# Attention and mixture-of-experts layer on one core: query products on VectorE, a second output bank, and a new order of loads and gates

## The chip, the cores and the metric

The kernel runs on one core of one Trainium2 chip, in one launch. The metric is the device time of one execution in microseconds, as the median of several runs; beside it stands one profiled execution, from which all rows below come. A core has TensorE (PE in the rows, its weight loads as PEld), VectorE (DVE), ScalarE (ACT), GpSimd (POOL) and SyncE (SP, which only starts transfers here). Each engine works through its own queue in order and waits on semaphores for the others.

## The reference

x has shape (4, 2048, 256), float32. With xn = layernorm(x), the result is x + attention(xn) + experts(xn). Attention is linear, with 16 heads of 16 dimensions:

```python
q = elu(xn @ Wq.T + bq) + 1;  k = elu(xn @ Wk.T + bk) + 1;  v = xn @ Wv.T + bv
kv = einsum('bthd,bthe->bhde', k, v)
denom = einsum('bthd,bhd->bth', q, k.sum(axis=1))
num = einsum('bthd,bhde->bthe', q, kv)
attention = (num / clip(denom, 1e-6))  @ Wo.T + bo
```

The experts are eight two-layer networks 256 → 512 → 256 with relu. Each token goes to the two experts with the largest gate values xn @ Wg, weighted by their softmax shares.

## The kernel before

**Tiles.** The 8192 tokens are 16 groups (GROUPS) of 512, each of 4 tiles of 128 tokens. A tile has one slot of the main loop, TT = 64. Four groups (GB) make a sequence. The gates work on units of 8 tiles (UT), UNITS = 8. A float32 product on TensorE is three float32r passes over a high and a low part (HI·HI, HI·LO, LO·HI); the helper `product` (its matmul is line 1079) issues them. So every operand is split: ScalarE copies the HI part, VectorE subtracts for the LO part (`leading_xn`/`rest_of_xn`, `leading_q`/`rest_of_q`).

**The slots.** Every engine runs the same loop over 94 slots (SLOTS), and what it issues in a slot, and in which order, is written out by hand. In slots 0 to 63 TensorE computes keys and queries of tile `at` (ps_k, ps_q), ScalarE and VectorE turn them into features (kf, qf: `key` L581/L753, `query` L759), and `sums` (L1110) accumulates k·xn for the sequence three slots later. Once per group a new x tile group is normalized: VectorE takes statistics (`tile_stats` L717) and seven small operations (`moments` L723), GpSimd the inverse deviation and shift (`inverse_deviation` L418), ScalarE the result xa (`normalize`, L571).

**Attention, one sequence later.** When a sequence's sums are there, each of its groups g gets its steps at fixed slots, given by `attention(x, first)` (slot 16 + first + 4g): at WEIGH = 7 the queries are multiplied by the key sums (`weigh`: weighed, 128x1024), at SCALE = 9 `denominators` (L863) reduces, clips and inverts them and `scale` multiplies the queries by the inverses; at TURN = 11 TensorE transposes them (`turn_queries`), at SPLIT = 12 ScalarE and VectorE split them into qs, at PROJECT = 13 and 14 `output_projection` (L1168) writes ps_o for the two pairs of tiles, and one slot later `add_attention` (L879) adds ps_o to the residual xr. For groups 0 to 11 `weigh` and `scale` run on GpSimd (L466, L474), for groups 12 to 15 on VectorE (L885, L892). The second of a pair waits for the add of the first, because there is one bank ps_o. Slots 64 to 93 hold only this attention tail.

**Gates and sends.** In the 8 slots after a unit's tiles, VectorE finds the top two experts (`top_values`, `top_experts`, `choose`; L788 makes `chosen`), TensorE ranks the tokens within their experts (`ranks` L1148), VectorE turns ranks into slots (`slots` L807), and GpSimd sends the rows of xa by indirect DMAs into `rows_by_expert` (`send` L493, L505). ScalarE's buffers of xa come free when the sends have landed. After the last unit VectorE makes tables of the expert and the row of each block (`tables` L923).

**Experts.** In the main loop the first-layer weights w1 are split and stored to DRAM (`store_w1`). After the slots come 71 blocks (BLOCKS) of 256 gathered rows. SP loads the rows (`load_rows` L389) and 1 MB of split weights (`load_w1` L383, two buffers w1b), TensorE turns the rows (ps_x), runs the first layer in two halves u of the 512 hidden columns (`first_layer`, ps_h; FU = 2) and the second (`second_layer`, ps_y), and GpSimd adds the weighted rows to the output by an indirect DMA (L542).

**The start.** SP starts x(0), x(1), Wk, Wg, Wq, the biases, x(2), Wv and Wo in this order. The layernorm's mean is folded into the projections' weights: VectorE adds a bias row to `staged`, ScalarE copies its HI part to wkq, VectorE makes the LO part. GpSimd makes constants for routing (`route_consts`, the last is token_id, L441); TensorE waits for them before its first key product, VectorE before its loop.

## Time and profile before

| | |
|---|---|
| runs | 932.57, 933.17, 935.87 us (median 933.17) |
| profiled execution | 932.0 us, span 930.3 us, mean granted TensorE clock 0.911 |
| TensorE busy | 777.7 us (84%) |
| VectorE busy | 455.8 us (49%) |
| GpSimd busy | 441.5 us (47%) |
| ScalarE busy | 373.9 us (40%) |
| moved by DMA | 175.31 MB, mean 188 GB/s |

The span falls into the start (0 to 25 us), the main loop (to about 347), the tail of attention (to about 454) and the experts. The busy shares are means over these; what limits a stage is read from that stage alone. In a row of the timeline the last bracket tells how long the engine had been idle before the instruction and what released it.

### The profile page before, as it was taken

What the parts mean: (1) busy time and instruction counts of PE and PEld (TensorE: products, weight loads), DVE (VectorE), ACT (ScalarE), POOL (GpSimd) and SP (SyncE); (2) the same over time, 40 slices, a digit from 0 to 9 for tenths busy, and PEclk for the clock granted to TensorE, in tenths of its full rate; (3) what the DMA queues carried; (4) which work ended last, traced back from release to release, by engine and by line L of the source; (5) the groups of instructions that cost most, each with busy time, mean ns of one, the idle gap of its engine ahead of it and who ended that gap; (6) DMA issues with size and microseconds to landing.
All of it is one profiled execution on the core that took longest, in us unless ns stands there. A gap on an engine that the chain in (4) does not pass through costs nothing.

```text
span 930.3 us, 18655 instructions
## 1 busy us (share of the span) xinstructions
PE 777.7 (84%) x5580; PEld 722.6 (78%) x5581; DVE 455.8 (49%) x1233; ACT 373.9 (40%) x858; POOL 441.5 (47%) x380
## 2 busy tenths in 40 slices
PE   2878568887888795577599999999999999999992
PEld 1767457676777583456499999999998999999992
DVE  4677386767676656654143343333433333333330
ACT  3776455344544440000044444434433433434440
POOL 3137767373657364700025364554535463544544
PEclk8999789798979887776599999999999999999997
DMA  4346435353535242422479899898989998998983
GB/s 150 122 150 202 151 127 197 117 184 115 201 120 187 90 172 69 147 82 91 149 243 259 257 254 253 228 258 232 255 251 227 261 256 224 264 254 228 268 203 40
DMA packets 65488, 175.31 MB, mean 188 GB/s; under 512 B 8994, under 2 KB 32548, under 8 KB 56356
## 3 DMA queue, kind: packets, MB, share of 16 engines
q1 hardware_dynamic: 31620, 128.68, 40.3%
q0 software_dynamic: 27168, 37.70, 21.5%
q10 hardware_dynamic: 6656, 8.39, 3.0%
q8 instruction: 22, 0.36, 0.2%
q14 instruction: 22, 0.18, 0.1%
HBM read 120.28 MB, written 54.46 MB: 188 GB/s over the span
## 4 chain that ended last, share of the span: by engine, by line
PE 54%; DMA 13%; DVE 12%; issue 7%; ACT 6%; POOL 4%; POOLq 1%; SPq 0%; ACTq 0%; DVEq 0%
PE ps_h L1079 17%; PE ps_y L1079 15%; DMA w1b<-w_split 8%; PE ps_o L1079 8%; DMA out<-ys,token_u 4%; POOL rows_by_expert L505 3%; PE ps_x L1235 3%; PE ps_q L1079 3%; PE ps_o L1175 2%; PE ps_g L1118 2%; ACT xa L571 2%; PE ps_k L1079 2%; DVE qs L877 2%; PE ps_t L1090 1%; DVE xr L883 1%
## 5 line engine op out<-in xcount | busy, mean ns | idle before, releaser
L542 POOL DMA_INDIRECT out<-ys,token_u x142 | 221.5, 1560 | 309.3 <-ACT ys L693 144.7
L1079 PE MATMUL ps_h<-xgs,w1b 128*128 128x256 f32 x1704 | 233.4, 286 | 13.0 <-DMA w1b<-w_split 11.1
L1079 PE MATMUL ps_y<-w2s,hts 128*128 x1704 | 227.1, 282 | 0.1
L1079 PEld LDWEIGHTS ps_h<-xgs,w1b 128*128 128x128 f32 x1704 | 212.0, 190 | 16.7 <-issue 10.1
L1079 PEld LDWEIGHTS ps_y<-w2s,hts 128*128 128x128 f32 x1704 | 213.5, 188 | 0.3 <-issue 0.3
L1055 DVE SCALAR_TENSOR_TENSOR hts<-ps_h,hts 128x512 fp32r<-128x512 f32 x142 | 98.2, 692 | 153.7 <-ACT hts L687 153.7
L505 POOL DMA_INDIRECT rows_by_expert<-xa,slot_u x124 | 123.4, 995 | 91.8 <-DVE slot_u L831 58.4
L687 ACT ACTIVATE hts<-ps_h 128x512 fp32r<-128x512 f32 x142 | 85.0, 598 | 118.3 <-PE ps_h L1079 118.3
L1079 PE MATMUL ps_k<-wkq,xns 128*128 128x264 f32 x384 | 69.7, 319 | 50.4 <-DVE kf L756 32.9
L1079 PEld LDWEIGHTS ps_k<-wkq,xns 128*128 128x128 f32 x384 | 56.2, 200 | 64.6 <-DVE kf L756 40.7
L1050 DVE TENSOR_TENSOR xgs<-ps_x,xgs 128x512 fp32r<-128x512 f32 x71 | 49.1, 692 | 86.2 <-ACT xgs L682 86.2
L693 ACT ACTIVATE ys<-ps_y,factor 128x256 f32<-128x256 f32 x142 | 59.5, 470 | 65.1 <-PE ps_y L1079 52.3
L682 ACT CAST xgs<-ps_x 128x512 fp32r<-128x512 f32 x71 | 41.7, 587 | 103.8 <-PE ps_x L1235 103.6
L1079 PE MATMUL ps_o<-ms,qs 128*128 128x256 f32 x384 | 83.0, 367 | 0.0
L1079 PE MATMUL ps_q<-wkq,xns 128*128 128x256 f32 x384 | 64.4, 308 | 21.4 <-DVE qf L761 21.1
L1079 PEld LDWEIGHTS ps_q<-wkq,xns 128*128 128x128 f32 x384 | 54.9, 206 | 27.2 <-DVE qf L761 27.2
L1079 PEld LDWEIGHTS ps_o<-ms,qs 128*128 128x128 f32 x384 | 67.2, 253 | 10.8 <-issue 6.2
L1118 PE MATMUL ps_g<-xa,kf 128*128 128x257 f32 x256 | 72.6, 410 | 0.0
L1175 PE MATMUL ps_o<-bo_both,ones_two 2*128 2x256 f32 x64 | 29.3, 458 | 32.8 <-DVE qs L877 19.6
L756 DVE SCALAR_TENSOR_TENSOR kf<-ps_k,kf 128x256 f32<-128x256 f32 x64 | 26.9, 420 | 58.5 <-ACT kf L588 58.5
L584 ACT ACTIVATE kf<-ps_k 128x256 f32<-128x256 f32 x64 | 24.5, 383 | 76.1 <-PE ps_k L1079 75.3
L1118 PEld LDWEIGHTS ps_g<-xa,kf 128*128 128x128 f32 x256 | 47.6, 205 | 4.6
(152 smaller groups left out, 812.9 us busy)
## 6 DMA issues: line engine op xcount, KB each, us to landing
w1b<-w_split SPq DMA_DIRECT2D x71, 1024.0 KB, 6.7
xg<-rows_by_expert SPq DMA_DIRECT2D x71, 266.0 KB, 5.0
xt<-in_L_attn_x SPq DMA_DIRECT2D x16, 512.0 KB, 3.6
wraw<-in_L_ffn_W ACTq DMA_DIRECT2D x32, 256.0 KB, 3.7
w_split<-w1p SPq DMA_DIRECT2D x16, 512.0 KB, 3.5
xr<-in_L_attn_x SPq DMA_DIRECT2D x16, 512.0 KB, 4.4
out<-xr SPq DMA_DIRECT2D x16, 512.0 KB, 2.6
out<-ys,token_u POOLq DMA_INDIRECT x142, 5.7
```

The costliest lines, as they stand in the source:

```text
L505: pool.indirect_dma_start(pairs_dram, bass.IndirectOffsetOnAxis(ap=index, axis=0), xa[:, (2 * w + t // TILES) % XRING, t % TILES, :], None ...
L542: pool.indirect_dma_start(out_tokens, bass.IndirectOffsetOnAxis(ap=token_u[:, k, s:s + 1], axis=0), ys[:, k, s], None, compute_op=ALU.add) ...
L682: nc.scalar.copy(xgs[:, k % 2, HI], ps_x[:, k % 2]).then_inc(xg_hi, 1)
L687: nc.scalar.activation(hts[:, k % 2, HI, 2 * u:2 * u + 2], ps_h[:, k % 2, u], ACT.Relu).then_inc(h_hi, 1)
L693: nc.scalar.activation(ys[:, k, s], ps_y[:, k % 2, s], ACT.Copy, scale=factor[:, k, s:s + 1]).then_inc(y_scaled, 1)
L756: nc.vector.scalar_tensor_tensor(out=kf[:, i % TILES], in0=ps_k[:, 0:C], scalar=1.0, in1=kf[:, i % TILES], op0=ALU.add, op1=ALU.max).then_ ...
L1050: nc.vector.tensor_tensor(xgs[:, k % 2, LO], ps_x[:, k % 2], xgs[:, k % 2, HI].bitcast(F32), ALU.subtract).then_inc(xg_split, 1)
L1055: nc.vector.scalar_tensor_tensor(out=hts[:, k % 2, LO, 2 * u:2 * u + 2], in0=ps_h[:, k % 2, u], scalar=0.0, in1=hts[:, k % 2, HI, 2 * u:2 ...
L1079: ins = nc.tensor.matmul(out, stationary(s_), moving(m_), start=first and i == 0, stop=last and i == len(PASSES) - 1)
L1118: ins = nc.tensor.matmul(ps_g[:, h, 0:C + 1], kf[:, t, h * P:(h + 1) * P], xa[:, n % XRING, t, 0:C + 1], start=u == 0, stop=u == NT - 1)
L1175: nc.tensor.matmul(ps_o[:, a_], ones_two[:, :], bo_both[:, :], start=True, stop=False)
L1235: ins = nc.tensor.transpose(ps_x[:, k % 2, h, s * P:(s + 1) * P], xg[:, k % 2, s, h * P:(h + 1) * P], ident[:, :])
```

## The change

- **Start.** SP starts x(0), Wg and the biases, then x(1) and x(2); Wk and Wq are started by ScalarE's queue, ahead of its other loads. ScalarE makes the HI part of the first tokens ahead of that of the weights, and VectorE the LO part likewise; the statistics of x(1) follow the weights. The wait for the route constants moves to `sums(0)` and `ranks` on TensorE and to `top_values` on VectorE.
- **Moments** go from VectorE to GpSimd, as eight small operations per group in `inverse_deviation`; the statistics get a second buffer.
- **Query products.** `weigh` and `scale` of all groups run on VectorE, behind `query`. The reduction follows `weigh` directly; clipping and inverting (`invert`) stay at SCALE, ahead of `scale`.
- **Gates.** `top_values`, `top_experts` and `choose` come behind `query` in a slot instead of behind `key`. The last unit has all three in its slot 0, `ranks` in slot 1, `slots` and `tables` in slot 2, and its sends from slot 2 on.
- **Second output bank.** For groups 12 to 15 the second pair of `output_projection` uses the bank ps_q, and the waits for the adds are loosened to match.
- **First-layer weights** are stored and loaded in two halves by hidden columns, each with its own semaphore. Half 0 is loaded ahead of the gathered rows, half 1 behind them; each waits until the same half of the block before last has been read.

```diff
...
-    w1_dram = nc.dram_tensor("w1_split", (E, P, HALVES, 2, F), F32, kind="Internal").ap()
+    w1_dram = nc.dram_tensor("w1_split", (E, FU, P, HALVES, 2, BLOCK), F32, kind="Internal").ap()
...
+        def out_bank(g, pair):
+            if g >= GROUPS - GB and pair == 1:
+                return ps_q[:, :].rearrange("p (a c) -> p a c", c=C)
+            return ps_o[:, :, :]
...
             load_x(0)
-            load_x(1)
-            sp.dma_start(staged[:, :, 0:C], rows(wk)).then_inc(proj_raw, 16)
             sp.dma_start(staged[:, :, C:KG], rows(wg)).then_inc(proj_raw, 16)
-            sp.dma_start(staged[:, :, KG:KG + C], rows(wq)).then_inc(proj_raw, 16)
...
+            load_x(1)
             load_x(2)
...
-                sp.dma_start(w1_dram[e][:, h], w1p[:, :, :].bitcast(F32)).then_inc(w1_stored, 16)
+                for u in range(FU):
+                    sp.dma_start(w1_dram[e, u][:, h], w1p[:, :, u * BLOCK:(u + 1) * BLOCK].bitcast(F32)).then_inc(w1_stored, 16)
...
+            def load_w1(b, k, u, e):
+                wait(sp, h_ready, FU * (b - 2) + u + 1)
+                sp.dma_start(w1b[:, k % 2, u].bitcast(F32), w1_dram[bass.ds(e, 1), u].rearrange("a p h i f -> (a p) h i f")
+                             ).then_inc(w1_in[k % 2][u], 16)
...
-                    load_rows(STEP * p + k, k)
-                    load_w1(STEP * p + k, k)
+                    load_w1(b, k, 0, e)
+                    load_rows(b, k)
+                    load_w1(b, k, 1, e)
...
+                mean, spread = stats[:, k, :, 1::3], stats[:, k, :, 2::3]
+                pool.wait_ge(stats_ready, TILES * (n + 1))
+                pool.tensor_tensor(msum[:, :], mean[:, :, 0], mean[:, :, 1], ALU.add).then_inc(m_step, 1)
...
+                pool.tensor_tensor(var_eps[:, :], msq[:, :], qsum[:, :], ALU.add).then_inc(var_ready, 1)
...
-                g = attention(at, WEIGH)
-                if g is not None and g < GROUPS - GB:
-                    weigh(g)
-                g = attention(at, SCALE)
-                if g is not None and g < GROUPS - GB:
-                    scale(g)
...
+                if w == UNITS - 1:
+                    if 2 <= u:
+                        send(w, u - 2, 6)
+                elif w is not None and u >= 3:
                     send(w, u - 3, 6)
...
+            act.dma_start(staged[:, :, 0:C], rows(wk)).then_inc(proj_raw, 16)
+            act.dma_start(staged[:, :, KG:KG + C], rows(wq)).then_inc(proj_raw, 16)
             load_ffn(0)
             load_ffn(1)
             normalize(0, 0)
             normalize(0, 2)
+            leading_xn(0)
             act.wait_ge(proj_made, 1)
...
             def weigh(g):
...
+                dve.wait_ge(q_weighed, g + 1)
+                wait(dve, den_inverted, g)
+                nc.vector.tensor_reduce(out=den[:, :, :], in_=weighed[:, :, :].rearrange("p t (h d) -> p t h d", d=D),
+                                        axis=AX.X, op=ALU.add).then_inc(den_summed, 1)
...
-                if w is not None and u == 3:
+                if w is not None and u == (3 if w < UNITS - 1 else 2):
                     slots(w)
                     if w == UNITS - 1:
                         tables()
+                if w == UNITS - 1 and u == 0:
+                    top_values(w)
+                    top_experts(w)
+                    choose(w)
...
-                g = attention(at, SCALE)
-                if g is not None:
-                    denominators(g)
...
                 if at < TT:
                     query(at)
+                if w is not None and w < UNITS - 1:
+                    if u == 0:
+                        top_values(w)
+                    if u == 1:
+                        top_experts(w)
+                        choose(w)
                 g = attention(at, WEIGH)
-                if g is not None and g >= GROUPS - GB:
+                if g is not None:
                     weigh(g)
                 g = attention(at, SCALE)
-                if g is not None and g >= GROUPS - GB:
+                if g is not None:
+                    invert(g)
                     scale(g)
...
-                wait(pe, o_added, 2 * g + pair)
+                wait(pe, o_added, 2 * g + pair - (1 if g > GROUPS - GB or (g == GROUPS - GB and pair) else 0))
+                bank = out_bank(g, pair)
...
-            pe.wait_ge(route_consts, ROUTE_CONSTS)
...
-                    pe.wait_ge(w1_in[k % 2], 16 * (2 * p + k // 2 + 1))
+                pe.wait_ge(w1_in[k % 2][u], 16 * (2 * p + k // 2 + 1))
...
```

## Rows read from the trace of the kernel before

**Rows 1.** Stretches: length; busy (count) PE, PEld, DVE, ACT, POOL; clock, DMA share, GB/s.

```profile
250.00:300.00 50.00, 43.18 (x264) 37.32 (x264) 35.61 (x110) 23.77 (x66) 31.77 (x29) 0.90 0.46 155
...
420.00:454.00 34.00, 22.92 (x90) 18.33 (x88) 11.56 (x16) 2.24 (x4) 0.00 (x0) 0.60 0.18 69
...
500.00:550.00 50.00, 50.00 (x426) 50.00 (x425) 19.90 (x41) 21.05 (x41) 26.26 (x18) 1.00 0.96 260
```

**Rows 2.** Timeline, start: start, us, engine, line, operation, out<-in, [idle before <-releaser].

```profile
8.38 0.20 POOL L426 TENSOR_TENSOR shift<-minus_mean,rstd 128x4 f32<-128x4 f32 x1
...
19.51 2.07 ACT L571 ACTIVATE xa<-xt,shift,rstd 128x256 f32<-128x256 f32 x4 [2.04 <-POOL shift L426]
...
22.47 1.66 PE L1079 MATMUL ps_k<-wkq,xns 128*128 128x264 f32 x6 [8.66 <-POOL token_id L441]
...
24.17 0.38 ACT L584 ACTIVATE kf<-ps_k 128x256 f32<-128x256 f32 x1 [2.07 <-PE ps_k L1079]
```

**Rows 3.** Timeline, the first unit's sends and the buffer that they free.

```profile
60.70 1.69 POOL L505 DMA_INDIRECT rows_by_expert<-xa,front_u  x1 [10.70 <-DVE front_u L834]
...
101.19 2.07 ACT L571 ACTIVATE xa<-xt,shift,rstd 128x256 f32<-128x256 f32 x4 [10.77 <-DMA rows_by_expert<-xa,slot_u]
```

**Rows 4.** Timeline, main loop: gates on VectorE, and first key products of three groups.

```profile
82.14 0.36 DVE L788 TENSOR_TENSOR chosen<-expert_iota,gidx_f 128x64 bf16<-128x64 f32 x2
...
172.06 2.35 POOL L471 TENSOR_TENSOR weighed<-qf,ksum 128x1024 f32<-128x1024 f32 x1
172.08 2.56 DVE L788 TENSOR_TENSOR chosen<-expert_iota,gidx_f 128x64 bf16<-128x64 f32 x2
...
237.21 1.07 PE L1079 MATMUL ps_k<-wkq,xns 128*128 128x264 f32 x6
...
255.96 1.09 PE L1079 MATMUL ps_k<-wkq,xns 128*128 128x264 f32 x6
...
281.67 0.96 PE L1079 MATMUL ps_k<-wkq,xns 128*128 128x264 f32 x6 [1.34 <-issue]
```

**Rows 5.** Groups by line and form: busy us, mean ns | idle before, releaser.

```profile
L471 POOL TENSOR_TENSOR weighed<-qf,ksum 128x1024 f32<-128x1024 f32 x12 | 28.4, 2365 | 0.9 <-issue 0.8
L478 POOL TENSOR_TENSOR qf<-qf,inv 128x1024 f32<-128x1024 f32 x12 | 26.0, 2168 | 26.2 <-DVE inv L872 26.1
...
L866 DVE TENSOR_REDUCE den<-weighed 128x64 f32<-128x1024 f32 x16 | 19.3, 1208 | 0.0
...
L889 DVE TENSOR_TENSOR weighed<-qf,ksum 128x1024 f32<-128x1024 f32 x4 | 4.9, 1216 | 0.0
L895 DVE TENSOR_TENSOR qf<-qf,inv 128x1024 f32<-128x1024 f32 x4 | 4.9, 1221 | 0.1
```

**Rows 6.** Timeline, transition: last unit's gates, tables, first projection behind them.

```profile
354.67 5.10 DVE L788 TENSOR_TENSOR chosen<-expert_iota,gidx_f 128x64 bf16<-128x64 f32 x2
...
370.38 0.16 DVE L935 TENSOR_TENSOR pairs_f<-slot_base,region_base 128x8 f32<-128x8 f32 x1
...
378.96 0.57 PE L1175 MATMUL ps_o<-bo_both,ones_two 2*128 2x256 f32 x1 [8.52 <-DVE qs L877]
```

**Rows 7.** Timeline, tail: reduction, and the two kinds of wait ahead of output_projection.

```profile
428.89 1.21 DVE L866 TENSOR_REDUCE den<-weighed 128x64 f32<-128x1024 f32 x1
429.03 0.41 PE L1175 MATMUL ps_o<-bo_both,ones_two 2*128 2x256 f32 x1 [2.25 <-DVE qs L877]
...
434.05 0.55 PE L1175 MATMUL ps_o<-bo_both,ones_two 2*128 2x256 f32 x1 [0.94 <-DVE xr L883]
```

**Rows 8.** Waits over the span: waited-for us in total, times, longest.

```profile
PE ps_h L1079 <- DMA w1b<-w_split: 11.1, 12, 3.0
```

**Rows 9.** Timeline, the first expert block's first-layer products.

```profile
460.01 2.90 PE L1079 MATMUL ps_h<-xgs,w1b 128*128 128x256 f32 x12 [2.98 <-DMA w1b<-w_split]
```

**Rows 10.** Transfers: count, KB each, median us from issue to landing.

```profile
w1b<-w_split SPq DMA_DIRECT2D x71, 1024.0 KB, 6.7
...
xt<-in_L_attn_x SPq DMA_DIRECT2D x16, 512.0 KB, 3.6
```

More of the change, by code:

```diff
@@ L180, in block_kernel @@
         f = ExitStack()
-        w1b = sb(f, "w1b", [P, 2, HALVES, 2, F], F32R)
+        w1b = sb(f, "w1b", [P, 2, FU, HALVES, 2, BLOCK], F32R)
         xg = sb(f, "xg", [P, 2, SUB, ROW])
@@ L244, in block_kernel @@
         t_step, table_ready = sem("t_step"), sem("table_ready")
-        w1_in, xg_in = [sem("w1_in0"), sem("w1_in1")], [sem("xg_in0"), sem("xg_in1")]
+        w1_in, xg_in = [[sem(f"w1_in{k}{u}") for u in range(FU)] for k in range(2)], [sem("xg_in0"), sem("xg_in1")]
         xg_turned, xg_hi, xg_split = sem("xg_turned"), sem("xg_hi"), sem("xg_split")
@@ L519, in _ @@
                     name_tokens(w)
-                if w is not None and u >= 3:
+                if w == UNITS - 1:
+                    if 2 <= u:
+                        send(w, u - 2, 6)
+                elif w is not None and u >= 3:
                     send(w, u - 3, 6)
-                elif 0 <= at // UT - 2 < UNITS and u == 0:
+                if 0 <= at // UT - 2 < UNITS - 1 and u == 0:
                     send(at // UT - 2, 5, 6)
@@ L559, in leading_ffn @@
                 if kind < HALVES:
-                    wait(act, w1_stored, 16 * (HALVES * e + kind))
+                    wait(act, w1_stored, 16 * FU * (HALVES * e + kind))
                 nc.scalar.copy(chunk_parts(c)[HI], wraw[:, c % 2]).then_inc(ffn_hi, 1)
@@ L655, in _ @@
                     leading_q(g)
-                if w is not None and u == 1:
+                if w is not None and u == (1 if w < UNITS - 1 else 0):
                     gate_exp(w)
@@ L882, in add_attention @@
                 part = xr[:, g % 2, 2 * pair:2 * pair + 2]
-                nc.vector.tensor_tensor(part, ps_o[:, :, :], part, ALU.add).then_inc(o_added, 1)
-            def weigh(g):
-                dve.wait_ge(q_ready, TILES * (g + 1))
-                dve.wait_ge(ksum_copied, g // GB + 1)
-                wait(dve, den_summed, g)
-                nc.vector.tensor_tensor(weighed[:, :, :], qf[:, g % QRING], ksum[:, :].unsqueeze(1).to_broadcast([P, TILES, C]),
-                                        ALU.mult).then_inc(q_weighed, 1)
-            def scale(g):
-                dve.wait_ge(den_inverted, g + 1)
-                by_dim = qf[:, g % QRING].rearrange("p t (h d) -> p t h d", d=D)
-                nc.vector.tensor_tensor(by_dim, by_dim, inv[:, :, :].unsqueeze(3).to_broadcast([P, TILES, HEADS, D]),
-                                        ALU.mult).then_inc(q_scaled, 1)
-            def first_moments(n):
-                tile_stats(n, range(TILES))
-                moments(n)
-            first_moments(0)
+                nc.vector.tensor_tensor(part, out_bank(g, pair), part, ALU.add).then_inc(o_added, 1)
+            tile_stats(0, range(TILES))
             dve.wait_ge(proj_raw, 48)
@@ L1006, in _ @@
                         tile_stats(n + 2, range(TILES - 1, TILES))
-                        moments(n + 2)
                     if t == 3 and n + 3 < GROUPS:
@@ L1014, in _ @@
                     key(at)
-                if w is not None and u == 0:
-                    top_values(w)
-                if w is not None and u == 1:
-                    top_experts(w)
-                    choose(w)
                 g = attention(at, SPLIT)
@@ L1213, in _ @@
                     by_output(s)
-                if w is not None and u == 2:
+                if w is not None and u == (2 if w < UNITS - 1 else 1):
                     ranks(w)
```

89 lines of the change are left out of this document (41 added, 48 removed).

## The prediction

> **What bounds the kernel now.** I read the busy time by stretch first [rows 1], then the timeline of the start, of one main-loop group and of the tail, and the waits last. Three stages with different limits show. In the main loop (250 to 300 us) TensorE is busy for 43 of 50 us, with VectorE, GpSimd and ScalarE all between 24 and 36 us: nobody is full, so the time goes in handing work on. In the attention tail (420 to 454 us) no engine passes 23 of 34 us and the granted clock is 0.60: a chain of dependent steps. In the feed-forward part (500 to 550 us) TensorE is busy all 50 us at clock 1.00, and the DMA engines are at 0.96 as well. Whatever the change does for VectorE or GpSimd is worth something in the first two stages only; in the third only the weight loads count. The profiled execution took 932.0 us (span 930.3), and the median of the three runs is 933.17; I sum against 932.0 and add 1.2 at the end.
>
> **A. The start.** TensorE's first key product begins at 22.47 after 8.66 us of waiting for a route constant that GpSimd makes (token_id) [rows 2]. The change takes that wait off the start (it moves to sums(0), three slots later, when the constants have long been there). What is late next: ScalarE. Its first key activation, at 24.17, stands behind normalize(1), which began at 19.51 after a wait for GpSimd's shift [rows 2]. In the new order shift(1) comes later still: x(1) is started behind the weights, its statistics behind the LO copy of the weights, and its moments are now small GpSimd operations. One such operation takes 0.20 (the shift at 8.38 [rows 2]); eight are added per group, 1.6 us. Earlier weights (the two big ones start from ScalarE's own queue, so x(0) and they no longer stand one behind the other) offset this. I take the first key activation at about 22.9, which is **-1.3**. Bounds: -6.5 if normalize(1) is not late (8.66 less the 2.07 that ScalarE waits at 24.17), and +1 if it is later by what its added operations cost without any gain.
>
> **B. The first unit's sends.** GpSimd's queue starts the first unit's scatter DMAs at 60.70, and the last to land releases ScalarE's buffer at 101.19, where it has waited 10.77 [rows 3]. Between them two groups' inverse_deviation run on the same queue, each now eight operations of 0.20 longer: 2 x 1.6 = 3.2. Against it, choose and the slots of the unit are ready a little earlier or later by their new place behind the query, and VectorE is rid of the seven moments operations; I take 1.4 back. **+1.8**, bounds -1 (the sends start earlier and nothing is added) and +5 (each small operation also waits for its predecessor, half as much again).
>
> **C. Slots 20 to 63.** Here GpSimd multiplies the queries by the key sums and the inverses, twelve times each at 2.37 and 2.17 us; the same products on VectorE take 1.22 each (four groups do so already) [rows 5]. While such a GpSimd product runs, VectorE's gates stand still: the same `chosen` operations take 0.36 at 82.14, where GpSimd multiplies nothing, and 2.56 at 172.08, beside the GpSimd product of 172.06 [rows 4]. The cost shows in the period: the group from 237.21 to 255.96 took 18.75, and the next, which has the gates of a unit, 25.71 (to 281.67) [rows 4]. The excess is 6.96 and there are five such groups. After the change GpSimd has no large product beside the gates, and the gates no longer stand between key and query on VectorE. Added per group on VectorE: 2 x 1.22 = 2.44 (the reduction, 1.21, is there already [rows 5]), less the seven small operations of the moments. VectorE is busy 35.6 of 50 us [rows 1], so the 2.44 finds room unless it lands before a key or query; both stand behind query in the order. I take half of the excess as recovered, 5 x 3.5 = 17.5, and 2.5 for the groups without gates: **-20**. Bounds: -30 (most of the excess) and -8 (the excess is gates plus a lower clock after the gaps, which stay).
>
> The Trainium skill has a rule that bears on this ("SBUF — State Buffer", section "Who interferes with whom"): a VectorE instruction with two SBUF inputs and a GpSimd instruction that reads SBUF exclude each other for a whole instruction. The 2.56 against 0.36 agrees. It also speaks against the change: the new VectorE products have two SBUF inputs and would hold off GpSimd's new small operations for 1.22 each; by it A and B would each be a microsecond or so worse, inside their bounds.
>
> **D. Transition and tail.** The last unit's gates begin one slot earlier, all at once, and its slots and tables one slot earlier. Today its `chosen` takes 5.10 at 354.67, the tables run at 370.38, and output_projection of group 10 waits 8.52 for the query split that stands behind them on VectorE, until 378.96 [rows 6]. I take 4.9 of the 8.52 as gone (the 5.10 falls back to 0.36, as it did at 82.14; the tables still stand there): -4.9. In the last groups output_projection waits 0.94 for the add that frees the only output bank [rows 7]; the second bank removes this wait, four times: -3.8. But the reduction (1.21 at 428.89) now follows its product directly, ahead of the rest of the query split for which TensorE waits 2.25 at 429.03 [rows 7]: about +1.2 in three of these groups, +3.6. Sum **-5.1**, taken as -5; bounds -10 (only gains) and 0 (the split wait takes all).
>
> **E. Feed-forward.** Per block 1 MB of first-layer weights goes over the SP queue (6.7 us to landing), and TensorE waits for it 12 times, 11.1 us in all, the longest 3.0 [rows 8, 10], at the first block [rows 9]. Now each half is released when the block before last has read that half, and each half is waited for where it is used. Nominal length of a block: 426 matmuls in 50 us [rows 1] at 52 per block (24 + 24 + 4 transposes) is 6.1 us. A half of first layer is about a fifth of that, so each gets two to three microseconds more lead, against a longest wait of 3.0. The later waits (8.1) go. At the first block the gathered rows start behind half 0, and their own turning and splitting fill most of the 3.0: -0.3. **-8.4**, bounds -11.1 (all waits) and 0.
>
> **Sum:** -1.3 + 1.8 - 20 - 5 - 8.4 = -32.9; 932.0 - 32.9 = 899.1, with the 1.2 of the median 900.3. I forecast **900**.
>
> **The rivals.**
> R1, VectorE becomes the bound of the main loop. The two products (2.44), less the moments (seven small operations, each taken like the 0.16 of 370.38 [rows 6], 1.1), are 1.3 net per group; if they land in the path in each of the eleven groups that reach this step inside the loop, 15 us come back: 915. For it: VectorE is the second busiest engine [rows 1]. Against: its queue has them behind query, and nobody waits for them for two slots. Chance 0.17.
> R2, the feed-forward part stays bound by transfers: the DMA share is 0.96 [rows 1], so a half released earlier may just land later in the same traffic; E is then -0.3 and the time 908. Chance 0.15.
> R3, the clock follows. The tail runs at 0.60 [rows 1]; with fewer gaps it could run at the upper level (2.4 GHz) more often. TensorE's 22.9 busy us of that stretch at 0.60 would be about 15.3 at 0.90, the level of the main loop: -7.6, over the two such stretches between 379 and 454 -15: 885. Chance 0.10.
> R4, slower: the halves go one after the other. 512 KB from x take 3.6 to land [rows 10]; if two halves of the same size on one queue do not overlap, a block needs 7.2 us of transfer, against the 6.1 + 11.1/71 = 6.26 it takes now: +0.94 x 71 = 67. With A to D (-24.5) that is 976. It decides for the stage from 6.26 us per pair of halves, and for the whole kernel from 6.26 + 24.5/71 = 6.6. Against it: today's 1 MB takes 6.7, less than twice 3.6, and the transfers of consecutive blocks overlap already, since 6.7 exceeds a block. Chance 0.06. The Trainium skill speaks for this one ("DMA: Bandwidth & Descriptors", section "Measured (HBM→SBUF, 128 partitions, SWDGE, issued from GpSimd)"): it asks for DMAs of at least 1 MiB, which today's loads are and the halves are not. No run here shows yet what two halves cost beside each other.
>
> **How the numbers follow.** Forecast 0.50, R1 0.17, R2 0.15, R3 0.10, R4 0.06, and 0.02 for anything else. The terms' bounds would add up only if all went one way; C is the widest, -30 to -8, so the forecast's own range is that of C alone, 890 to 912. The range takes in R2, R1 up to 7 us above its time, and R3 down to 7 us below its own: **878 to 922**. What this kernel's measurement can tell from no change is about 0.5%, 4.7 us: 928.5 to 937.8. R1 together with a poor C would fall there, 0.04. Faster 0.90, same 0.04, slower 0.06 (R4).
>
> **What would show it.** Right: the 8.66 at the start gone and the first key activation near 22.9; `chosen` at 0.36 in every unit; groups with gates at 21 to 22 us instead of 25.7; ScalarE's wait of 10.77 near 13; the 0.94 waits gone in the last four groups and the 2.25 wait nearer 3.5; TensorE's waits for w1b under 3 us in all. Wrong: the w1b waits grow or appear in both halves (R4); groups without gates longer than 18.75 with TensorE waiting for VectorE's key or query (R1); the w1b waits unchanged (R2); the tail's granted clock above 0.60 (R3).

## The result, and the profile of the changed kernel

The changed kernel took 898.59 us (median of 4 runs, 897.02 to 901.82) against 932.87 of the kernel before on the same chip: a ratio of 0.9644, 95% interval 0.9589 to 0.9700. Measured again beside the experiments it took 899.32, ratio 0.9680 (0.9621 to 0.9739). The forecast was 900. The profiled execution has a span of 895.2 us.

The span falls into stages at instructions that both kernels have: the first activation of a key product on ScalarE (tile 0, then tile 20, then tile 63), the first transposes of gathered rows (ps_x), the last scatter-add. The last line is what remains to the end of the span.

| stage (us) | before | changed | changed, second profile | forecast |
|---|---|---|---|---|
| start to first key activation | 24.17 | 23.55 | 22.63 | A -1.3 |
| to that of slot 20 | 79.50 | 84.60 | 85.17 | B +1.8 |
| to that of slot 63 | 242.20 | 214.66 | 219.06 | C -20 |
| to the first ps_x | 110.08 | 109.60 | 109.19 | D -5 |
| to the last scatter-add | 469.07 | 457.53 | 458.53 | E -8.4 |
| to the end of the span | 5.28 | 5.26 | 5.32 | |

The same stretches as in [rows 1], from the changed kernel; its attention tail lies some 24 us earlier, and the second line has the same distance from the first ps_x as there. Columns as there.

```profile
250.00:300.00 50.00, 43.96 (x288) 38.18 (x289) 38.44 (x136) 26.83 (x75) 23.96 (x35) 0.97 0.52 168
...
396.40:430.40 34.00, 22.59 (x87) 18.24 (x86) 10.95 (x15) 2.24 (x4) 0.00 (x0) 0.60 0.23 80
...
500.00:550.00 50.00, 49.58 (x420) 49.38 (x419) 18.97 (x41) 20.98 (x40) 25.94 (x17) 1.00 0.98 255
```

In the main loop TensorE does 288 matmuls in 50 us instead of 264, with VectorE busier and GpSimd less busy. The end of the tail is as empty and as slowly clocked as it was. The start and the first unit's sends, from the timeline of the changed kernel, against [rows 2, 3]:

```profile
16.48 1.69 PE L1064 MATMUL ps_k<-wkq,xns 128*128 128x264 f32 x6 [2.91 <-DVE wkq L900]
20.83 0.20 POOL L448 TENSOR_TENSOR shift<-minus_mean,rstd 128x4 f32<-128x4 f32 x1
21.06 2.07 ACT L575 ACTIVATE xa<-xt,shift,rstd 128x256 f32<-128x256 f32 x4 [5.61 <-POOL shift L448]
23.55 0.37 ACT L588 ACTIVATE kf<-ps_k 128x256 f32<-128x256 f32 x1
...
61.44 1.71 POOL L512 DMA_INDIRECT rows_by_expert<-xa,front_u  x1 [9.90 <-DVE front_u L822]
...
105.66 2.07 ACT L575 ACTIVATE xa<-xt,shift,rstd 128x256 f32<-128x256 f32 x4 [14.20 <-DMA rows_by_expert<-xa,slot_u]
```

TensorE's first key product is 6 us earlier (16.48 against 22.47), and nearly nothing of it arrives: ScalarE waits 5.61 for the shift of x(1), normalizes, and comes to the first key at 23.55. The wait of 10.77 for the sends is 14.20 now.

### The profile page after: what moved, and what is told of

Its sections match the earlier page's. It is cut to its first block, busy times and chain, and to the rows that moved or that the text cites. A ratio compares the mean times of both kernels' runs of the same rounds, so it can differ in the third digit from the quotient of the medians.

```text
span 895.2 us, 18991 instructions
## 1 busy us (share of the span) xinstructions
PE 765.0 (85%) x5580; PEld 714.5 (80%) x5581; DVE 443.0 (49%) x1145; ACT 372.2 (42%) x858; POOL 421.5 (47%) x484
## 4 chain that ended last, share of the span: by engine, by line
PE 48%; DMA 16%; DVE 11%; issue 9%; ACT 8%; POOL 5%; POOLq 1%; ACTq 0%; SPq 0%; DVEq 0%
DMA out<-ys,token_u 14%; PE ps_h L1064 13%; PE ps_y L1064 13%; PE ps_o L1064 7%; PE ps_q L1064 3%; POOL rows_by_expert L512 3%; ACT xa L575 3%; PE ps_o L1164 2%; PE ps_x L1223 2%; PE ps_g L1105 2%; PE ps_k L1064 2%; DVE qs L878 2%; DMA xg<-rows_by_expert 2%; PE ps_t L1075 1%; ACT kf L592 1%
## 5 line engine op out<-in xcount | busy, mean ns | idle before, releaser
L512 POOL DMA_INDIRECT rows_by_expert<-xa,slot_u x124 | 130.7, 1054 | 98.6 <-DVE slot_u L819 63.5
L1105 PE MATMUL ps_g<-xa,kf 128*128 128x257 f32 x256 | 68.9, 393 | 0.0
L1064 PE MATMUL ps_o<-ms,qs 128*128 128x256 f32 x336 | 66.8, 345 | 0.0
L1064 PE MATMUL ps_q<-wkq,xns 128*128 128x256 f32 x384 | 60.9, 297 | 4.7 <-DVE qf L748 4.7
L1064 PEld LDWEIGHTS ps_o<-ms,qs 128*128 128x128 f32 x336 | 53.6, 232 | 8.8 <-issue 3.8
L1028 DVE SCALAR_TENSOR_TENSOR factor<-block_row,done_rows,xg 128x2 f32<-128x2 f32 x71 | 15.8, 222 | 83.3 <-DMA out<-ys,token_u 56.5
L1223 PE MATMUL ps_x<-ident,xg 128*128 128x128 f32 x284 | 43.5, 276 | 10.1 <-DMA xg<-rows_by_expert 10.0
```

The costliest lines, as they stand in the source:

```text
L512: pool.indirect_dma_start(pairs_dram, bass.IndirectOffsetOnAxis(ap=index, axis=0), xa[:, (2 * w + t // TILES) % XRING, t % TILES, :], None ...
L1064: ins = nc.tensor.matmul(out, stationary(s_), moving(m_), start=first and i == 0, stop=last and i == len(PASSES) - 1)
L1105: ins = nc.tensor.matmul(ps_g[:, h, 0:C + 1], kf[:, t, h * P:(h + 1) * P], xa[:, n % XRING, t, 0:C + 1], start=u == 0, stop=u == NT - 1)
L1223: ins = nc.tensor.transpose(ps_x[:, k % 2, h, s * P:(s + 1) * P], xg[:, k % 2, s, h * P:(h + 1) * P], ident[:, :])
```

## Experiments

All are the changed kernel with one edit, the last two with several, timed against the kernel before in the same series. The kernel before varied from 916 to 940 us there (medians 925.8 to 927.4), so ratios and stages of the profiles count more than the medians. Its one profile, at 932.0, lies some 5 us above these medians, so the gains of the stages, read against it, may be too high by as much in all. The last four were timed in a series of their own, on another chip, where the changed kernel was not timed.

| kernel | us | ratio to before, 95% interval |
|---|---|---|
| products_back | 919.9 | 0.9946 (0.9907 to 0.9985) |
| gates_back | 905.63 | 0.9756 (0.9675 to 0.9836) |
| moments_back | 894.37 | 0.9657 (0.9575 to 0.9739) |
| w1_whole | 908.76 | 0.9802 (0.9724 to 0.9879) |
| after_again (no edit) | 899.32 | 0.9680 (0.9621 to 0.9739) |
| weigh_late | 883.3 | 0.9525 (0.9468 to 0.9582) |
| spare_product | 917.14 | 0.9876 (0.9817 to 0.9935) |
| spare_fill | 901.09 | 0.9707 (0.9650 to 0.9764) |
| one_bank | 901.97 | 0.9745 (0.9691 to 0.9799) |
| start_back | 901.94 | 0.9741 (0.9697 to 0.9784) |
| combined | 879.79 | 0.9514 (0.9472 to 0.9555) |
| combined_soon | 868.92 | 0.9411 (0.9352 to 0.9470) |

> The changed kernel itself once more, to have its stages beside the other runs of this chip and to see how much a stage moves from one execution to the next. All theories: 895 to 902, each stage within 1.5 us of the first profile of the changed kernel.

How far a stage moves by itself: the stretch from slot 20 to 63 took 214.7, 216.6, 216.7, 217.9, 218.9 and 219.1 in the six profiles that have the same loop there (the two of the changed kernel, weigh_late, w1_whole, one_bank, start_back). So the 1.5 us expected for each stage was too narrow; 4.4 is nearer, and the middle, 217.3, is the better figure for the changed kernel.

### Which part gave the main loop its time

```diff
...
+                g = attention(at, WEIGH)
+                if g is not None and g < GROUPS - GB:
+                    weigh(g)
+                g = attention(at, SCALE)
+                if g is not None and g < GROUPS - GB:
+                    scale(g)
                 w, u = unit(at)
...
+                g = attention(at, SCALE)
+                if g is not None and g < GROUPS - GB:
+                    reduce(g)
+                    invert(g)
                 if at < TT:
...
-                if g is not None:
+                if g is not None and g >= GROUPS - GB:
                     weigh(g)
+                    reduce(g)
...
```

> The changed kernel, with the products of groups 0 to 11 on GpSimd again (weigh and scale there, reduction and inverses on VectorE ahead of the key, as before); all else stays, the gates behind the query too. Theory 1, the products on GpSimd and the gates on VectorE hold each other off: most of the 27.5 us that slots 20 to 63 gained goes again, about +20 us against the changed kernel (916 to 924), groups with gates near 25.5 us, and some chosen pairs at 2 us or more. Theory 2, the gain came from the place of the gates behind the query: under +8 us (below 907), groups with gates near 23.5 us, chosen stretched or not.

```diff
                     key(at)
+                if w is not None and w < UNITS - 1:
+                    if u == 0:
+                        top_values(w)
+                    if u == 1:
+                        top_experts(w)
+                        choose(w)
                 g = attention(at, SPLIT)
...
                 if at < TT:
                     query(at)
-                if w is not None and w < UNITS - 1:
-                    if u == 0:
-                        top_values(w)
-                    if u == 1:
-                        top_experts(w)
-                        choose(w)
```

> The changed kernel with the gates of units 0 to 6 behind the key again, ahead of the query. Theory 1 (the products' engine makes the difference): at most +5 us, 897 to 904, chosen stays at 0.36. Theory 2 (the gates' place does): +15 to +25 us, 913 to 924, groups with gates 25 us or more, TensorE waiting for VectorE's qf.

From slot 20 to 63: before 242.2; gates behind the query but products on GpSimd (products_back) 241.4; products on VectorE but gates behind the key (gates_back) 222.5; both 217.3. So without the products all the rest of the change, the gates' place included, is worth 0.8 us in this stage, and without the gates' place 19.7; beside the products, the gates' place is worth about 5, a little above the expected 0 to +5 in the medians (905.63 against 899.3) and only little above the spread of 4.4. Theory 1 stands. But `chosen` is 0.36 in every unit of products_back; in four units it is an instruction shortly before it, gden (the denominator of the gates' softmax), that stands still now. From the timeline of products_back:

```profile
269.19 1.94 POOL L500 TENSOR_TENSOR qf<-qf,inv 128x1024 f32<-128x1024 f32 x1
270.21 3.42 DVE L790 TENSOR_SCALAR gden<-gexp 128x8 f32<-128x8 f32 x1
...
271.23 2.37 POOL L493 TENSOR_TENSOR weighed<-qf,ksum 128x1024 f32<-128x1024 f32 x1
273.55 0.16 DVE L792 CAST gidx_f<-gidx 128x16 f32<-128x16 uint32 x1
273.75 0.36 DVE L797 TENSOR_TENSOR chosen<-expert_iota,gidx_f 128x64 bf16<-128x64 f32 x2
```

gden, 0.15 elsewhere, begins beside one GpSimd product and ends at 273.63, with the next (273.60). Whichever instruction meets the product pays; the sign of it is not one tile's duration but any small VectorE instruction that ends with a long one of GpSimd. Beside products on GpSimd, the place of the gates only chose which. But in this trace VectorE also waits for GpSimd's result, so the next two runs separate the two.

```diff
...
+            same = ident[:, :].unsqueeze(1).to_broadcast([P, 2 * TILES, P])
+            spare = w2s[:, HI, E - 1].bitcast(F32).rearrange("p f (a c) -> p (f a) c", c=P)
...
+                wait(pool, spare_made, spares[0])
+                pool.tensor_tensor(spare, same, same, ALU.mult).then_inc(spare_made, 1)
...
+                for first in (WEIGH, SCALE):
+                    g = attention(at, first)
+                    if g is not None and g < SPARES:
+                        spare_work()
...
```

> The changed kernel with added work: GpSimd does 16 products of 128x1024 (groups 0 to 7, at the slots of weigh and scale before the change) of a constant into a buffer that nobody reads; the real products stay on VectorE. Nobody waits for them, so only what they do to other engines' instructions and to GpSimd's own queue shows. Lock theory (a product on GpSimd stops VectorE's two-input instructions): stretched instructions of VectorE again, 1 to 2.5 us each, some ten of them, and +8 to +18 us, 907 to 916. Handshake theory (VectorE's queue stood still because the reduction waited for GpSimd's product, behind the sends): no or few stretched instructions, under +4 us, below 903.

In spare_fill the one line is `pool.memset(spare, 1.0)`.

> The same with fills of 128x1024 by a constant in place of the products: GpSimd reads nothing there. Lock theory: no instruction of VectorE that was stretched by the product is stretched by the fill, and the time is within 4 us of the changed kernel (895 to 903). If occupied GpSimd time alone is what costs (sends and moments later), the fill costs as much per microsecond as the product.

The added products cost 17.8 us (917.14 against 899.32), although nobody waits for them; the fills cost 1.8. From slot 20 to 63, where they all lie, spare_product takes 237.7 and spare_fill 221.1, against 217.3. The product takes 1.92 us and the fill 0.97, 16 of each: 30.6 and 15.5 us of GpSimd. Occupied time alone would make the fill cost half as much; it costs a tenth. From the timeline of spare_product, then of spare_fill:

```profile
172.33 2.66 DVE L801 TENSOR_TENSOR share<-share,gexp 128x8 f32<-128x8 f32 x1
173.05 1.90 POOL L496 TENSOR_TENSOR w2s<-ident 128x1024 f32<-128x1024 f32 x1
175.02 2.06 DVE L805 TENSOR_TENSOR slot_of<-chosen,share 128x64 f32<-128x64 bf16 x2
175.05 1.95 POOL L496 TENSOR_TENSOR w2s<-ident 128x1024 f32<-128x1024 f32 x1
```

```profile
167.91 1.62 DVE L785 TENSOR_SCALAR gden<-gexp 128x8 f32<-128x8 f32 x1
168.02 1.52 DVE L787 CAST gidx_f<-gidx 128x16 f32<-128x16 uint32 x1
168.53 0.97 POOL L495 MEMSET w2s<- 128x1024 f32 x1
169.57 0.96 POOL L495 MEMSET w2s<- 128x1024 f32 x1
169.59 0.36 DVE L792 TENSOR_TENSOR chosen<-expert_iota,gidx_f 128x64 bf16<-128x64 f32 x2
```

`share` (the weight of an expert, 0.17 elsewhere) and `slot_of` (0.36) end at 174.99 and 177.08, with the products (174.95 and 177.00). Nine instructions of VectorE are stretched in spare_product by over 0.6 us beyond the median of their kind, 18.3 us together, none in the changed kernel, two in spare_fill. So being held off is enough, and the handshake theory is not needed for the size. Six of the nine begin beside a send of GpSimd, 0.3 to 0.8 us ahead of the row of the product, and are held until the product ends; the changed kernel has the same sends and none so stretched, so where in GpSimd's queue the hold begins is not shown. The fill is not without effect: it holds gden and the cast (both one-input), while `chosen`, with two inputs, runs beside a fill in its usual 0.36. The Trainium skill says so ("SBUF — State Buffer", section "Who interferes with whom"): a VectorE instruction with two SBUF inputs contends with a GpSimd instruction that reads SBUF and not with one that only writes it, while casts and tensor_scalar can run in a mode with two ports in which they contend with GpSimd. These rows agree.

The same count finds ten such instructions from slot 20 to 63 in the kernel before, 19.8 us together: 12.7 in the five groups with gates and 7.1 in those without. What the holds do to TensorE, the same stretch tells (columns as in [rows 1]), of the kernel before, the changed kernel and spare_product:

```profile
103.67:345.87 242.20, 199.90 (x1185) 172.10 (x1186) 167.86 (x506) 117.43 (x325) 144.69 (x132) 0.88 0.45 152
```

```profile
108.15:322.81 214.66, 184.00 (x1185) 160.57 (x1186) 163.71 (x470) 116.32 (x325) 123.56 (x186) 0.95 0.52 173
```

```profile
107.71:345.36 237.65, 197.76 (x1185) 171.69 (x1186) 181.47 (x470) 117.69 (x324) 157.42 (x202) 0.88 0.47 156
```

For the same 1185 matmuls TensorE stood idle for 42.3 us before, 30.7 after and 39.9 in spare_product, and was busy for 199.9, 184.0 and 197.8 at a granted clock of 0.88, 0.95 and 0.88. So about half of the gain is less waiting and the other half TensorE's own speed, and the added products take both back. That the 18.3 us of holds come so near to the 17.8 of the total is therefore in part chance. The second profile of the changed kernel has 29.9 idle and 189.1 busy at 0.92: its spread of 4.4 is one of the clock.

### The moments and the first unit's sends

The edit of moments_back takes the eight small operations out of inverse_deviation and puts the seven on VectorE, behind tile_stats, as before:

```diff
...
             tile_stats(0, range(TILES))
+            moments(0)
...
                         tile_stats(n + 2, range(TILES - 1, TILES))
+                        moments(n + 2)
...
```

> The changed kernel with the moments on VectorE again (seven small operations per group). The send queue theory: inverse_deviation between the first unit's sends takes 1.5 us instead of 3.3, twice, so ScalarE's wait for the first unit's sends falls from 14.2 to about 10.7 and the group it lies in from 30.4 to about 27: -3.5 us, 895. Rival, the moments are worth more off VectorE: each group of the loop is 0.3 to 0.8 us longer, 16 groups, and the total is 898 to 906 although the wait is shorter.

The wait fell from 14.2 to 11.1 and the group it lies in from 30.4 to 27.3, as the send queue theory has it; the total, 894.4 against 899, points the same way, though the intervals overlap. In the timeline of the changed kernel, inverse_deviation between two sends takes 3.3 us (68.73 to 72.03); in the one before, 1.5 (67.48 to 68.97):

```profile
67.25 1.45 POOL L512 DMA_INDIRECT rows_by_expert<-xa,front_u  x1 [0.30 <-issue]
68.73 0.21 POOL L431 TENSOR_TENSOR msum<-stats 128x4 f32<-128x4 f32 x1
...
71.67 0.20 POOL L448 TENSOR_TENSOR shift<-minus_mean,rstd 128x4 f32<-128x4 f32 x1
72.03 1.09 POOL L512 DMA_INDIRECT rows_by_expert<-xa,front_u  x1 [0.16 <-issue]
```

```profile
67.48 1.05 POOL L423 TENSOR_TENSOR rstd<-var_eps,minus_half 128x4 f32<-128x4 f32 x1
68.61 0.21 POOL L426 TENSOR_TENSOR shift<-minus_mean,rstd 128x4 f32<-128x4 f32 x1
68.97 1.04 POOL L505 DMA_INDIRECT rows_by_expert<-xa,front_u  x1 [0.16 <-issue]
```

The moments also delay the start: with them on VectorE the first key activation comes at 20.66 instead of 22.6 to 23.6. The rival's price did not show: slot 20 to 63 took 217.4, the middle of the changed kernel's.

### The start

```diff
...
             load_x(0)
+            load_x(1)
+            sp.dma_start(staged[:, :, 0:C], rows(wk)).then_inc(proj_raw, 16)
...
             pe.wait_ge(proj_split, 1)
+            pe.wait_ge(route_consts, ROUTE_CONSTS)
...
```

> The changed kernel with the old order of the start (transfers on SP alone, x(1) ahead of the weights, first tokens split behind the weights, TensorE's wait for the route constants ahead of the first key), the moments still on GpSimd. Theory, the new order gains but the moments on GpSimd's queue behind the constants eat most of it: first key activation 2 to 4 us later than 22.6 to 23.6, and +2 to +4 us, 901 to 903. Rival, the order gains nothing: within 1 us of 899.

First key activation 25.23, some 2 us later; 901.94. But at the first key activation of group 1 the two stand 0.7 to 1.1 us apart (37.97 against 37.32 and 36.87), so most of what the new order gains is given back within a group. At the total, 2.6 us, against a figure from another chip, lie inside the intervals: the theory is borne out by the stage and not by the total.

### The tail

```diff
-                if g is not None:
+                if g is not None and g <= LATE:
+                    weigh(g)
+                g = attention(at, WEIGH + 1)
+                if g is not None and g > LATE:
                     weigh(g)
```

with LATE = 9.

> The changed kernel with the product and reduction of groups 10 to 15 one slot later, behind the rest of the query split of the group before. Theory, the reduction and product on VectorE hold up that split in the tail: TensorE's waits for qs ahead of the projections of groups 10 to 14 fall from 2.7 to 3.2 us each to the 1.4 that group 15 shows, where VectorE has nothing ahead of it: 1.3 to 1.8 five times, -7 to -9 us, 890 to 892. Rival, the chain only shifts: the later product makes the inverses and the scaled queries late for the turn, and TensorE waits for qf instead; gain under 2 us, 897 to 899.

The gain was 16 us, twice what was expected. From the timeline of the changed kernel (group 14) and then of weigh_late (group 13), one group of the tail each:

```profile
401.34 1.21 DVE L855 TENSOR_TENSOR weighed<-qf,ksum 128x1024 f32<-128x1024 f32 x1
...
402.58 1.22 DVE L859 TENSOR_REDUCE den<-weighed 128x64 f32<-128x1024 f32 x1
403.72 1.28 DVE L878 TENSOR_TENSOR qs<-ps_t,qs 128x512 fp32r<-128x512 f32 x2
...
405.06 0.57 PE L1164 MATMUL ps_o<-bo_both,ones_two 2*128 2x256 f32 x1 [3.23 <-DVE qs L878]
405.56 1.65 PE L1064 MATMUL ps_o<-ms,qs 128*128 128x256 f32 x6
```

```profile
381.65 1.49 DVE L879 TENSOR_TENSOR qs<-ps_t,qs 128x512 fp32r<-128x512 f32 x2 [0.77 <-ACT qs L635]
...
383.06 1.22 DVE L856 TENSOR_TENSOR weighed<-qf,ksum 128x1024 f32<-128x1024 f32 x1
383.19 0.38 PE L1168 MATMUL ps_o<-bo_both,ones_two 2*128 2x256 f32 x1 [1.40 <-DVE qs L879]
...
384.31 1.22 DVE L860 TENSOR_REDUCE den<-weighed 128x64 f32<-128x1024 f32 x1
384.71 0.97 PE L1068 MATMUL ps_o<-ms,qs 128*128 128x256 f32 x6
```

The wait fell as expected, from 2.73 to 1.40 in group 13 and from 3.23 to 1.62 in group 14. Over the span TensorE's waits for qs fell from 22.2 to 10.7 us, while those for xr rose from 7.4 to 8.9 (in groups 10 and 11 from 0.94 each to 1.90 and 3.12): some of the wait only moved. What was not expected: six matmuls take 0.97 instead of 1.65. The stretches of groups 12 and 13 of each kernel, from projection to projection (the first two lines the changed kernel's, the last two weigh_late's), tell why:

```profile
380.00:392.00 12.00, 9.47 (x36) 7.60 (x36) 6.55 (x8) 1.17 (x2) 0.00 (x0) 0.53 0.23 85
392.00:405.00 13.00, 9.62 (x36) 7.81 (x36) 6.96 (x11) 1.07 (x2) 0.00 (x0) 0.63 0.22 82
```

```profile
373.30:383.20 9.90, 8.49 (x37) 6.80 (x37) 7.01 (x10) 1.17 (x2) 0.00 (x0) 0.66 0.28 106
383.20:390.60 7.40, 5.79 (x36) 4.63 (x37) 6.90 (x10) 1.07 (x2) 0.00 (x0) 1.00 0.32 121
```

With shorter waits between the products TensorE was granted 2.4 GHz for the whole of group 13 (1.00, 7.4 us), which in the changed kernel ran mostly at 1.2 GHz (0.63, 13 us). From the first projection of group 10 to that of group 15, in the kernel before, the changed kernel and weigh_late:

```profile
378.96:441.20 62.24, 47.10 (x197) 38.30 (x197) 33.66 (x48) 6.15 (x11) 11.95 (x11) 0.68 0.28 101
```

```profile
350.16:416.46 66.30, 51.12 (x196) 41.37 (x196) 33.88 (x48) 6.25 (x11) 8.18 (x8) 0.62 0.27 98
```

```profile
346.84:400.68 53.84, 42.19 (x197) 34.18 (x197) 36.64 (x50) 6.25 (x11) 10.39 (x9) 0.75 0.36 130
```

From the changed kernel to weigh_late the time fell from 66.3 to 53.8 us; TensorE's busy time there fell from 51.1 to 42.2 us, its idle time from 15.2 to 11.7. So the smaller part of the gain is the waits themselves, and the larger one TensorE's own speed behind them. Not all groups got it alike: the others of weigh_late are at 0.65 to 0.86, and in combined and combined_soon below, which have the same order of the tail, groups 12 to 14 are all at 0.66 or 0.67 and take 10.0 to 10.4 us; the 1.00 is that of one profile. Another 4.8 us lie ahead of group 10's projection (27.4 to 22.6 from the last key activation).

```diff
-            if g >= GROUPS - GB and pair == 1:
+            if False:
...
-                wait(pe, o_added, 2 * g + pair - (1 if g > GROUPS - GB or (g == GROUPS - GB and pair) else 0))
+                wait(pe, o_added, 2 * g + pair)
```

> The changed kernel with a single output bank again in the last four groups. Theory, the second bank removes the 0.94 us between the two pairs and nothing else: TensorE's waits for xr of 0.94 are back four times, +3 to +5 us, 902 to 904. Rival, the wait for the query split takes it up, since VectorE is the later one there: the waits for qs shrink by about the same and the time stays within 1.5 us, 897 to 901.

The single bank costs 2.7 us in the median against the 899.32 of the other chip, inside the intervals; in the profile TensorE's waits for xr are 11.2 us in 9 waits instead of 7.4 in 5: 3.8 more, four times 0.94. The waits for qs stayed (21.7 against 22.2), so the rival falls.

### The expert part

```diff
-                    load_w1(b, k, 0, e)
-                    load_rows(b, k)
-                    load_w1(b, k, 1, e)
+                    load_rows(STEP * p + k, k)
+                    load_w1(STEP * p + k, k)
```

with the loads, stores, buffers and waits of the kernel before.

> The changed kernel with the first-layer weights stored and loaded whole again, in the old order behind the gathered rows. Theory, earlier release and two separate waits gave the 11.5 us of the expert part: TensorE's waits for w1b are 8 to 13 us in all again, +9 to +12 us, 907 to 911. Rival, the expert part is set by the transfers' rate and gained for another reason (the sends and stores end earlier): under +4 us, below 903, waits for w1b under 5 us.

From the waits of w1_whole, then from the waits and the transfers of the changed kernel, against [rows 8, 10]:

```profile
PE ps_h L1061 <- DMA w1b<-w_split: 9.8, 8, 3.1
```

```profile
PE ps_x L1223 <- DMA xg<-rows_by_expert: 10.0, 3, 8.8
...
w1b<-w_split SPq DMA_DIRECT2D x142, 512.0 KB, 4.9
```

The waits for w1b are gone in the changed kernel and back with whole loads; from the first ps_x to the last scatter-add w1_whole takes 466.2, the changed kernel 457.5 and 458.5: 8 us of the 11.5, close to the waits. The theory stands. The other 2.9 us (469.1 before, 466.2 with whole loads) have no experiment. The wait of 8.8 is the first gathered rows, behind the first half of the weights now (6.5 before, 6.1 in w1_whole): from the last group's first projection to the first ps_x, 15.95 and, in the second profile, 15.53 against 14.75 before.

### A faster version

combined is the changed kernel with the later product in the tail, the moments of groups 0 to 6 on VectorE, and the first gathered rows ahead of the first half of the weights. combined_soon adds the first unit's gates, ranks, slots and sends one slot earlier:

```diff
+        SOON = (0, UNITS - 1)
...
-                if w == UNITS - 1:
+                if w in SOON:
                     if 2 <= u:
                         send(w, u - 2, 6)
...
-                if w == UNITS - 1 and u == 0:
+                if w in SOON and u == 0:
                     top_values(w)
```

> The changed kernel with the later product in the tail (groups 10 to 15), the moments of groups 0 to 6 on VectorE and those of the later ones on GpSimd, and the gathered rows of the first block ahead of the first half of its weights. If the parts add: 883.3 less 5 (start and first unit's sends) less 1 (first block) = 877. If the start's gain is taken up later by the first unit's sends: 881.

> The same, with the first unit's gates, ranks, slots and sends one slot earlier as the last unit has them. If the send queue sets the group with ScalarE's wait of 11 to 14 us: its sends start about 3 us earlier and the wait is as much shorter, 3 us below the combined kernel. Rival, the earlier gates hold up the keys of that slot by as much: within 1 us of it.

combined took 879.79, between its two expectations. combined_soon took 868.92, 11 us below it where 3 were expected, and 30 below the changed kernel. From its timeline, the wait of 14.20:

```profile
95.07 2.07 ACT L583 ACTIVATE xa<-xt,shift,rstd 128x256 f32<-128x256 f32 x4 [6.01 <-DMA rows_by_expert<-xa,slot_u]
```

The wait is 5 us shorter than the 11.1 of combined, and the first key activation of slot 20 comes at 97.55 instead of 102.10. The sends start 1.9 us earlier (56.66 against 58.54), not 3; but the last of the 28 that the buffer waits for starts 4.6 earlier (92.52 against 97.07), since the second inverse_deviation falls behind it now (shift at 94.63) and no longer between the sends (94.10). Of the 7.8 us between the two spans the profiles place 4.6 here. Another 3.2 lie between slot 63 and the first ps_x, 2.7 of them from the last group's first projection on (14.10 against 11.39), where the last six matmuls take 1.65 in combined and 0.97 in combined_soon: TensorE's clock again. The rest of the 11 us between the medians has no place in the profiles; the profiled run of combined is its fastest, 876.6.

## Why the prediction was right, step by step

- **The total** came within 1.4 us of the forecast, but four terms were off, in opposite directions: C was better by 3 to 8 us and E by 2 to 3, B and D were each worse by 3 to 5. The total was more exact than its steps, and that is luck.
- **A** (-1.3): -0.6 and -1.5. The reason was right as well: the 8.66 went and ScalarE behind the shift of x(1) was late next. The bound of -6.5 is misread: 2.07 is what ScalarE could gain with normalize(1) where it was, and with that out of its way the whole 8.66 would have been the bound.
- **B** (+1.8; measured +5.1 and +5.7, just beyond its bound of +5): the two inverse_deviations cost 3.6, as reckoned (3.2). The 1.4 taken back for VectorE's relief did not exist: the sends started at 61.44 instead of 60.70 [rows 3]. And group 0 itself took 1.1 us longer in the changed kernel (13.77 against 12.71), which gives the start's gain back; no step had it.
- **C** (-20; measured -27.5 and -23.1, inside its bounds): the mechanism is shown by spare_product. The mis-sized part is the 2.5 for groups without gates. With group periods from first key activation to first key activation, the five groups 6, 8, 10, 12 and 14 gained 4.4, 3.1, 2.5, 3.1 and 6.5, 19.5 in all (17.5 forecast); the groups 5, 7, 9, 11, 13 gained -0.8, 3.3, 3.3, 0.0 and 2.4, 8.2 in all. In the second profile it is 20.1 and 3.3, in the mean of the six profiles 19.3 and 5.8. Reading only `chosen` was too narrow: before, the product also met gden, msum, the weights' split and the masks. And the one pair of groups that was read, 18.75 and 25.71, is not typical: group 11 was the shortest without gates from group 6 on, the groups 7, 9 and 13 took 21.8, 23.9 and 22.2, so the excess of 6.96 is not that of a gate. That half of it, 17.5 over five groups, came so near what those groups gained is in part luck. The clock, which the sum left where it was, gave about half of this gain.
- **D** (-5; measured -0.5 and -0.9, inside its bounds): to the first projection of group 10 the time from the last key activation fell from 33.1 to 27.4, -5.7 (-4.9 forecast). The failed step is the tail, which was held to cancel: from that projection to that of group 15 it grew from 62.2 to 66.3. Its waits did cancel. Those for qs of groups 11 to 14 grew by 3.8 in all (1.63 and 2.25 to 2.73 and 3.23 in groups 13 and 14; 3.6 forecast, in three groups), those for xr fell by 3.8, and TensorE's idle time there was 15.1 before and is 15.2. What grew is its busy time, from 47.1 to 51.1 for the same work, with the granted clock down from 0.68 to 0.62; the sum had no term for it. It goes with the longer waits for qs: one_bank, which has them and the waits for xr too, is at 0.60, and weigh_late, which shortens them, at 0.75. What in them decides on the clock is not shown. What was not reckoned either is that the product itself stood ahead of the split already in the kernel before: order alone was worth 16 us. The last 1.2 us are the first gathered rows (see E).
- **E** (-8.4; measured -11.5 and -10.5): the w1b waits went, R4 (halves one after the other) did not come: halves land in 4.9 us against 6.7 for the whole, DMA share 0.98, and no wait. The Trainium skill's rule of at least 1 MiB for a DMA ("DMA: Bandwidth & Descriptors", section "Measured (HBM→SBUF, 128 partitions, SWDGE, issued from GpSimd)") would have spoken for the whole loads, and the runs decide against it here. Of the gain, w1_whole shows 8 us. The wait for the first gathered rows grew from 6.5 to 8.8 and made the last stretch of D's stage 0.8 to 1.2 us longer, which no term had.
- **R1** did not come: VectorE is busy 38.4 of 50 us and the groups are shorter. **R2** did not come. **R3** came in neither profile of the changed kernel (0.62 from group 10 to 15, against 0.68 before); weigh_late shows that it was there to be had.
- The rule of the Trainium skill weighed in C ("SBUF — State Buffer", "Who interferes with whom") told the mechanism rightly. Its other side came otherwise than forecast, and small: up to the end of the loop six small operations of GpSimd take 0.57 to 0.69 instead of 0.20 and end with VectorE's split of the first-layer weights (0.68, two inputs), and only one, a copy (1.03 instead of 0.21), ends with a product. Together these are 3.5 us on GpSimd's queue.

## What to carry to other kernels

A long GpSimd instruction that reads SBUF beside a busy VectorE holds up VectorE's instructions, whoever waits for it; in this kernel that cost about as much as the held instructions were longer, half of it through TensorE's clock. Look for small VectorE instructions that end exactly with a long GpSimd one, and move the long one to VectorE if that has room. When work moves onto an engine with an in-order queue, put it behind whatever another engine waits for in that slot; in the tail here that order was worth 16 us, nearly half of what the whole change gave. A sum of waits is not yet a time: in the tail the waits cancelled as forecast, and the clock cost 4 us. Small operations belong on the queue in which nothing urgent stands: eight of 0.2 us cost 1.8 us per group among the sends here, while seven on VectorE showed no price.

## What was not expected of the hardware

- A fill by GpSimd, which reads nothing, held a one-input VectorE tensor_scalar (1.62 instead of 0.15) and a cast (1.52 instead of 0.17), but not a two-input instruction (0.36 beside it).
- In the tail 3.5 us less idle time over five groups went with a rise of TensorE's granted clock from 0.62 to 0.75 (to 1.00 in one group of one profile) and 8.9 us less busy time; the same six matmuls took 1.65 us in one group and 0.97 in another.
- With the idle time unchanged (15.1 and 15.2 us) but put into fewer and longer waits, the clock of the same stretch was 0.62 instead of 0.68.
